# The output product of each attention round moved between the first unit's scores and the second unit's transposes

### Which function is being tuned?

```python
x = x + _L2_xattn_ref(_layernorm(x, axis=-1), ctx_4096, Wq, Wk, Wv, Wo, q_norm_w, k_norm_w)

def _L2_xattn_ref(latents, context, Wq, Wk, Wv, Wo, q_norm_w, k_norm_w):
    kv = jnp.concatenate([context, latents], axis=1)
    q = rms_norm((latents @ Wq).reshape(...), q_norm_w)
    k = rms_norm((kv @ Wk).reshape(...), k_norm_w)
    v = (kv @ Wv).reshape(...)
    scores = jnp.einsum('bhgqd,bhkd->bhgqk', qg, k) * scale
    probs = jax.nn.softmax(scores, axis=-1)
    out = jnp.einsum('bhgqk,bhkd->bhgqd', probs, v)
    return out.reshape(bsz, q_len, HEADS * HEAD_DIM) @ Wo
```

### What does the change do?

In rounds 1 to 6 the step `("Wo", g - 1)` stands behind the scores of the first unit and ahead of the transposes of the second unit. Before, it stood behind the scores of both units and their `X` and `R`, ahead of `KT`. No operation is added or taken away.

```diff
-        out += [("T", 2 * g), *s0, ("T", 2 * g + 1), *s1, *([("QR", 3)] if g == 4 else []), *x0, *x1, *(scaled(g - half - 1) if g > half else []), *r0, *r1,
-                *([("Wo", g - 1)] if g else []), *of("KT", g + 2), *([("W", ("E", "w_o4", n_kv - 1)), ("PK", 2)] if g == half + 1 else []),
+        out += [("T", 2 * g), *s0, *([("Wo", g - 1)] if g else []), ("T", 2 * g + 1), *s1, *([("QR", 3)] if g == 4 else []), *x0, *x1, *(scaled(g - half - 1) if g > half else []), *r0, *r1,
+                *of("KT", g + 2), *([("W", ("E", "w_o4", n_kv - 1)), ("PK", 2)] if g == half + 1 else []),
```

### What does the profiler show before the change?

How to read it: one execution, slowest core, us unless ns; L and a number is a source line. 1 busy time by engine, 2 the same in 40 slices (tenths; PEclk the granted TensorE clock), 3 DMA queues, 4 the chain that set the end, 5 groups by cost and what they waited for, 6 DMA issues and landing times.

```text
span 678.1 us, 9762 instructions; the slowest of 8 cores (666.4 to 678.1 us)
## 1 busy us (share of the span) xinstructions
PE 642.6 (95%) x3634; PEld 525.6 (78%) x3634; DVE 446.1 (66%) x810; ACT 339.4 (50%) x762; POOL 120.5 (18%) x122
## 2 busy tenths in 40 slices
PE   6799999999999999999999999999999898899996
PEld 2599788888888988898987688886686767778763
DVE  6777747777776686677687567625456518977633
ACT  3556436566665565566665244535777526511101
POOL 1100001222222121222222000000334215600000
PEclk8999999999999999999999899999999988899999
DMA  8566600311111111110203155414251715666910
GB/s 210 179 186 192 212 1 15 111 63 62 63 63 63 63 62 63 63 62 23 103 1 125 44 205 187 122 63 170 81 187 62 245 67 221 235 251 217 293 41 8
DMA packets 16573, 79.45 MB, mean 117 GB/s; under 512 B 2384, under 2 KB 3664, under 8 KB 9616
## 3 DMA queue, kind: packets, MB, share of 16 engines
q1 hardware_dynamic: 16528, 78.84, 35.0%
HBM read 78.70 MB, written 0.13 MB: 116 GB/s over the span
## 4 chain that ended last, share of the span: by engine, by line
PE 74%; DVE 14%; issue 6%; ACT 4%; DMA 2%; POOL 0%; SPq 0%; ACTq 0%; POOLq 0%; DVEq 0%
PE banks L785 16%; PE banks L787 16%; PE banks L786 16%; PE banks L1035 7%; PE banks L803 5%; PE banks L1124 3%; PE banks L807 2%; PE banks L991 2%; DVE w_A_lo L1532 2%; PE banks L1133 2%; PE banks L1066 1%; DVE nbias L1557 1%; DVE PT_lo L1387 1%; ACT w_A_hi L1255 1%; DVE w_B_lo L1532 1%
## 5 line engine op out<-in xcount | busy, mean ns | idle before, releaser
L1773 POOL TENSOR_SCALAR prob<-prob,rinv 128x768 f32<-128x768 f32 x80 | 73.8, 925 | 333.4 <-DVE rinv L1561 333.3
L1342 ACT ACTIVATE PT_hi<-banks 128x384 fp32r<-128x384 f32 x160 | 70.3, 491 | 60.9 <-PE banks L1035 60.6
L1387 DVE TENSOR_TENSOR PT_lo<-banks,PT_hi 128x384 fp32r<-128x384 f32 x160 | 81.2, 547 | 1.5 <-ACT PT_hi L1342 1.3
L1335 ACT ACTIVATE prob<-banks,nbias 128x768 f32<-128x768 f32 x80 | 72.5, 906 | 13.1 <-DVE nbias L1557 12.3
L1557 DVE TENSOR_REDUCE nbias<-banks 128x1 f32<-128x768 f32 x80 | 75.1, 940 | 2.6 <-PE banks L787 2.5
L1035 PE MATMUL banks<-ident,prob 128*128 128x128 f32 x480 | 68.0, 277 | 9.2 <-DVE PT_lo L1387 8.2
L1035 PEld LDWEIGHTS banks<-ident,prob 128*128 128x128 f32 x480 | 54.0, 141 | 14.4 <-issue 9.7
L785 PE MATMUL banks<-KX_hi,QX_hi 128*128 128x512 f32 (+1 forms) x160 | 56.5, 353 | 1.5 <-DVE QX_lo L1548 1.5
L786 PE MATMUL banks<-KX_lo,QX_hi 128*128 128x512 f32 (+1 forms) x160 | 54.7, 342 | 0.0
L787 PE MATMUL banks<-KX_hi,QX_lo 128*128 128x512 f32 (+1 forms) x160 | 54.6, 341 | 0.0
L785 PE MATMUL banks<-PT_hi,VX_hi 128*128 128x512 f32 (+1 forms) x144 | 52.8, 367 | 0.0
(11 more groups left out here) (289 smaller groups left out, 1549.9 us busy)
## 6 DMA issues: line engine op xcount, KB each, us to landing
raw_B<-in_w_o SPq DMA_DIRECT2D x15, 1024.0 KB, 5.2
raw_A<-in_w_q SPq DMA_DIRECT2D x12, 1024.0 KB, 5.7
scale<-in_scale_w SPq DMA_DIRECT2D x6, 1024.0 KB, 6.5
raw_A<-in_w_ex SPq DMA_DIRECT2D x4, 1024.0 KB, 5.0
raw_B<-in_w_ex SPq DMA_DIRECT2D x4, 1024.0 KB, 5.0
raw_A<-in_w_gu SPq DMA_DIRECT2D x6, 512.0 KB, 3.8
raw_Q<-in_w_q SPq DMA_DIRECT2D x3, 1024.0 KB, 9.6
pk<-in_packed_w SPq DMA_DIRECT2D x6, 512.0 KB, 6.9
```

What stands on the lines that cost most here:

```text
L1335: copy(probs(block, u)[:, :], S[u % 2], ACT.Exp, bias=nbias[:, u % 4:u % 4 + 1], accum_out=rsum[:, u % 4:u % 4 + 1]).then_inc(sem("exp"), 1)
L1342: copy(turned_probs(block, u, 0, half), src, ACT.Copy).then_inc(sem("hi"), 1)
L1387: tt_(dst, src, f32(hi_), ALU.subtract).then_inc(sem(done), 1)
L1773: nc.gpsimd.tensor_scalar(p[:, :], p[:, :], rinv[:, u % 4:u % 4 + 1], 1.0, ALU.mult, ALU.mult)\
```

### What were the times without the change?

| | us |
|---|---|
| median of 3 runs | 674.94 (674.65 to 675.61) |
| the profiled execution's own time | 679.98 |
| its span on the slowest core (of eight: 666.4 to 678.1) | 678.1 |
| TensorE busy in the span | 642.6 (95%) |
| VectorE busy | 446.1 (66%) |
| ScalarE busy | 339.4 (50%) |

### What did the forecast say?

The prediction took TensorE to bound these rounds, so that a gain could only come out of waits. Its sum was 674.9 + 1.9 + 1.5 - 1.1 = 677.2 us, with a range of 673.5 to 680.0 us.

### Faster or slower?

Run time went up by 3.4%.

The changed kernel took 698.28 us (median of four runs, 696.14 to 698.93), the kernel before 675.28 us beside it; the ratio is 1.0338, with a 95% interval from 1.0308 to 1.0369. In all four of those executions some cores, two at least, had a mean granted clock of 0.96 to 0.97. In the profiled one their clock was 0.81 from about 598 us to the end, which added some 10 us to the slowest core. So about 13 us are the change's own.

What follows compares the result with a forecast made beforehand.

Steps and rivals of the forecast that it cites:

- The product fills little of the waits in rounds 5 and 6, as it needs the low part of the heads, and gains 1.1 us.: Rounds 5 and 6: product starts only some 0.6 us before the second unit's transposes did; 1.1 us gained for both together.
- The value weights of round 2 come 1.9 us later, and the wait grows by as much.: Round 2: the value-weight split, behind the second unit's exponential, comes later; TensorE's 0.57 us wait grows by 1.9 us.
- Keys and probabilities of round 4 come later and start VectorE's long conversion later, 1.5 us.: Round 4: late keys and normalised probabilities delay the VectorE conversion that starts behind them, costing 1.5 us more.
- the prediction's two terms: The predicted losses: 1.9 us from round 2's value-weight split and 1.5 us from round 4's late keys and probabilities.
- The wait of round 3 for the query weights doesn't absorb the delay.: Round 3: queries load behind a split in the same ScalarE queue, so TensorE's 2.76 us wait absorbs none of the delay.
- A longer wait may lower the clock.: Round 2: a longer TensorE wait may lower the granted clock; it widened the range, with no size in the sum.
- The product fills most of both waits and gives back about 1.9 us in two rounds, to 671.5 us.: Strongest opposite case, rounds 5 and 6: waits filled, late exponentials find slack, 671.5 us; faster by over 0.2% had chance 0.18.
- Slower, 677.2 us, no more than 680.0.: Whole kernel: 677.2 us forecast, upper end of range 680.0 us; slower by over 0.2% had chance 0.62.
- the 2.3 us of the sum: Whole kernel: predicted net loss over 674.9 us, from losses of 1.9 and 1.5 us less a gain of 1.1 us.

### Why was the prediction right in its direction and far off in its size?

The main cause of the measured outcome: put between the first unit's scores and the second unit's transposes, the output product waits in rounds 5 and 6 for the low part of its weights, which GpSimd finishes 1.8 and 3.4 us after everything else that the product needs (as seen with the low part left out), so TensorE stands idle for 4.2 and 4.5 us; and in rounds 1 to 4 the later second unit pushes back work that TensorE waits for. Each costs about 7 us: with the product moved in rounds 5 and 6 alone, the attention's stretch from round 1 to the first matmul of the next layer was 6.7 us longer, moved in rounds 1 to 4 alone 7.1 us, and moved in all six 14.1 us. Of the 14.1 us, 11.2 us are idle time of TensorE, and in 2.9 us it works longer on the same matmuls at a lower clock. The rest of the 23 us by which the first timing was slower is a granted clock of 0.81 on part of the cores.

- *The product fills little of the waits in rounds 5 and 6, as it needs the low part of the heads, and gains 1.1 us.* This is the step that failed. The prediction took the low part of the heads as the last thing the product needs, at about 571.4 us. The product also waits for the low part of the output weights. GpSimd makes it in 5.58 us, behind the normalising of the probabilities, and had it ready at 573.27 us, 1.95 us before the product started in its old place, but 1.9 us after the low part of the heads. The move used up that slack: TensorE's two waits of 2.4 and 2.8 us became 4.2 and 4.5 us, with up to 1.6 us more for GpSimd's normalising, and instead of a gain of 1.1 us the two rounds cost 6.7. From one product to the next the chain of waits now goes over GpSimd (from 560 to 600 us its split is 26.5% of the chain, its normalising 10.2%), so TensorE, which the prediction took as the bound of all these rounds, does not bound these two. With the low part of the weights left out in these two rounds the product waited 2.4 and 1.1 us, until 0.1 us behind the low part of the heads, and the stretch fell from 124.7 to 117.3 us, 1.9 us of it for the matmuls left out. The other 5.6 us are most of the 7.0 us that these rounds add to the move in rounds 1 to 4, which shows the cause; against them stands a new wait, of 2.9 us on that core, for GpSimd's next split. The Trainium skill, page "PSUM — Partial Sum Buffer", section "Engine vs sequencer instructions", says that GpSimd's queue is a strict first-in first-out. The trace agrees: normalising (to 567.3 us), the output weights (from 567.3 us) and a later layer's weights (from 572.8 us) come in list order.
- *The value weights of round 2 come 1.9 us later, and the wait grows by as much.* The mechanism was right: the wait grew from 0.57 to 2.04 us, by 1.5 us, and it was 0.6 us again when rounds 1 to 4 kept the old order.
- *Keys and probabilities of round 4 come later and start VectorE's long conversion later, 1.5 us.* No row was given for the 1.5 us, but they came out about right: TensorE waits 1.2 us ahead of the key transposes of round 4, and 0.5 us longer in rounds 5 and 6 when these keep the old order. The list was too short, though. The move in rounds 1 to 4 alone cost 7.1 us in that stretch where the prediction's two terms came to 3.4. TensorE also waits 1.1 us for the keys' norm and 0.4 us ahead of the key transposes in round 1, and for some 2.5 us it was busy longer with the same matmuls, mostly at a lower clock. That these waits come of the later second unit is read from the trace; they weren't undone one by one.
- *The wait of round 3 for the query weights doesn't absorb the delay.* It did in part on the profiled cores: 2.76 us became 1.36 us, and the projection behind it ran in 3.65 us where it had taken 6.66 us. Four of the eight cores did not have this wait before, and there was nothing to absorb with.
- *A longer wait may lower the clock.* The prediction named this for round 2 and priced it at nothing in its sum. It came behind the waits of rounds 5 and 6: the product's matmuls started 0.43 us apart, at a granted clock of 0.50, where they do so 0.23 us apart elsewhere at 1.00: the 1.2 GHz level instead of the 2.4 GHz one. With 18 matmuls on constants in each wait they started 0.24 us apart at most, and the kernel took 685.6 us beside 689.4 us. The intervals of the two ratios (1.0098 to 1.0169 and 1.0137 to 1.0236) overlap; but in the profiled executions the stretch was at most 121.7 us on the eight cores with filled waits and at least 124.5 us without, 4.6 us between the shortest of each. That is about what this clock costs in the changed kernel; part of it, behind shorter waits, was there before the change.
- *The product fills most of both waits and gives back about 1.9 us in two rounds, to 671.5 us.* It filled neither. The sum doesn't come out either: 674.9 less 1.9 is 673.0.
- *Slower, 677.2 us, no more than 680.0.* The direction held. The change's own cost was 12.6 us on the second chip (0.0186 of the 675.5 us that the kernel before took there), more than five times the 2.3 us of the sum.

The lower clock behind round 6 stays open. In the first timing cores 0, 1, 6 and 7 of the profiled execution ran at 0.81 to the end; core 6 took 71.0 us from the first matmul of the next layer where core 3, at 1.00, took 61.4 us. That is 9.6 us for equal work. On a second chip no core of the same kernel was below a mean of 0.98 in five of six executions, with the same waits (8.7 us in sum for the low part of the weights), and the kernel before had cores below 0.95 there in five of eleven. So neither the move nor its idle stretches is shown to cause it. On the chip where the parts of the move were timed the kernel before had it in none of seven executions and the move in rounds 5 and 6 in three of five, so whether the move makes it more frequent isn't settled.

### What carries over to other kernels?

Before a step is moved ahead, list every wait that it has, and for each when its producer is done, also those that never show as a wait because they have slack in the old place: slack of 2 us was all that hid a 5.6 us split on GpSimd. A step list that orders all engines moves the work behind a step on all of them; where TensorE is busy 95% of the time, a delay of ScalarE and VectorE by the length of one product comes back as a wait wherever their results were just in time.

### What did the runs show of the hardware that was not expected?

The granted clock had a third value that holds over long stretches, 0.81 of full speed, neither of the two levels 1.2 and 2.4 GHz. The busy time by stretches from 598 to 640 us, of core 6 and core 3 in the same execution of the changed kernel (us, busy time of PE, PEld, DVE, ACT and POOL, granted clock, DMA share, GB/s):

```profile
598.00:640.00 42.00, 41.41 (x221) 33.74 (x221) 29.62 (x45) 4.88 (x8) 3.28 (x3) 0.81 0.64 211
```

```profile
598.00:640.00 42.00, 41.49 (x276) 34.77 (x275) 32.82 (x48) 5.14 (x10) 0.55 (x1) 1.00 0.75 257
```

TensorE is as busy on both, but core 6 gets through 221 matmuls where core 3 gets through 276. Before its clock fell, core 6 had stood idle (4.2 and 4.5 us) and resumed just as core 3 had.
